# Head of a decoder layer on 8 cores: identity and shift matrices made on chip, a smaller second load, and the third mixing tile last

### What does this kernel compute?

```python
# x: (8, 256, 128), normalised over its last axis
x_last = jnp.concatenate([jnp.zeros_like(x[:, :1]), x[:, :-1]], axis=1)
b_a = x_last - x
xx = x + b_a * miu_x
h = jnp.tanh(xx @ A).reshape(5, B * T, 32)      # xx @ A is (8, 256, 160): a flat reshape
miu = jnp.einsum('smk,skc->smc', h, Bp).reshape(5, B, T, C) + lam
x5 = x[None] + b_a[None] * miu
w_in, k_in, v_in, r_in, g_in = (x5[0], x5[1], x5[2], x5[3], x5[4])
w = td_miu + jnp.tanh(w_in @ tdA) @ tdB
k = k_in @ Wk.T * jnp.exp(jnp.minimum(w, 0.0))
v = v_in @ Wv.T
r = r_in @ Wr.T
g = jnp.tanh(g_in @ Wg1) @ Wg2
y = wkv6(r, k, v, w, u)                          # recurrence over the 256 tokens
```

### What was edited?

`xmix` becomes `first`: two mixing tiles, the small columns, and one column per tile that says which row has a predecessor. `early` becomes the own rows, A and the third mixing tile. GpSimd makes the identity (a memset and a select); VectorE makes the shift matrix from it, one operation per mixing tile. One of the 13 products on a constant is dropped. TensorE's register load of the turn and its arithmetic move ahead of the first transpose. The third mixing tile is normalised, transposed and mixed later, around the W slot's product, and its group's coefficients follow the W slot's input product; all five tanh of that group then stand behind the decay's tanh. The W slot's coefficients come from five products, one for each block, all onto the same 32 partitions, and one tanh of 32x260 replaces five of 32x52. The lists of indices and the waits follow from that.

```diff
@@ -50,7 +50,7 @@
 SLOTS = [(0, 1), (2, 3), (4,)]
 PROJECTED = [(0, 1), (1, 3), (3, NS)]
 
-LN_MIX, LN_OWN, LN_X, LN_F = 0, MT, MT + NK, MT + 2 * NK
+LN_MIX, LN_OWN, LN_X, LN_F = (0, 1, 2 + NK), 2, MT + NK, MT + 2 * NK
 NLN = MT + 3 * NK
 
 
...
@@ -62,7 +62,8 @@
     return out, at
 
 
-EARLY, NEARLY = _offsets((("ident", P), ("shift", NS * SRC), ("A", NS * LR), ("cols", 12), ("own", NK * C)))
+FIRST, NFIRST = _offsets((("mix0", C), ("mix1", C), ("follows", MT), ("cols", 12)))
+EARLY, NEARLY = _offsets((("own", NK * C), ("A", NS * LR), ("mix2", C)))
 BLOCK = (0, 1, 1, 2, 2)
 COPY = (0, 0, 1, 0, 1)
 PROJ, NPROJ = _offsets((("bp", 2 * C), ("tdA", C), ("WkT", C), ("tdB", C), ("WrT", C)))
...
@@ -104,10 +105,13 @@
         ps = stack.enter_context(nc.psum_tensor("ps", [P, 8 * 512], F32))
         bank = [ps[:, i * 512:(i + 1) * 512] for i in range(8)]
 
-        xmix = sb("xmix", [P, MT, C])
+        first = sb("first", [P, NFIRST])
         early = sb("early", [P, NEARLY])
         EA = {n: early[:, o:o + w] for n, (o, w) in EARLY.items()}
-        ident, shift, A = EA["ident"], EA["shift"], EA["A"]
+        EA.update({n: first[:, o:o + w] for n, (o, w) in FIRST.items()})
+        eye = sb("eye", [P, P])
+        ident, A = eye[:], EA["A"]
+        shift = sb("shift", [P, NS * SRC])
         col = {n: EA["cols"][:, i:i + 1] for n, i in COL.items()}
         turn = EA["cols"][0:1, 11:12].bitcast(I32)
         xnat = EA["own"].rearrange("p (k c) -> p k c", k=NK)
...
@@ -252,6 +257,8 @@
         MIU = [bank[b][:, 0:S] for b in (0, 1, 7, 5, 7)]
         MIXED = (W_, R_, K_, G_, V_)
         HB = (7, 2, 5)
+        MIX_T = (bank[0], bank[1], bank[5])
+        MIX_D = (bank[3], bank[4], bank[5][:, S:])
         Y = (4, 5)
         OT = ((2, 3), (4, 5))
         FIN = (6, 4)
...
@@ -319,6 +326,9 @@
             g = nc.gpsimd
             g.memset(neghalf[:], -0.5).then_inc(init_p, 1)
             g.memset(xT[:, 0:1], 0.0).then_inc(init_p, 1)
+            g.memset(eye[:], 1.0).then_inc(ones_done, 1)
+            pool.wait_ge(ones_done, 1)
+            g.affine_select(eye[:], eye[:], [[-1, P]], ALU.is_equal, 0.0, base=0, channel_multiplier=1).then_inc(ident_done, 1)
             g.memset(hT[:], 0.0).then_inc(init_p, 1)
 
             def norm_rstd(n, first, tiles):
...
@@ -328,9 +338,10 @@
                 g.tensor_tensor(rstd[:, t], ve[:, t], neghalf[:, t], ALU.pow).then_inc(ln_rstd, 1)
 
             pool.wait_ge(init_p, 3)
-            norm_rstd(0, LN_MIX, 1)
-            norm_rstd(1, LN_MIX + 1, MT - 1)
+            for k in range(2):
+                norm_rstd(k, LN_MIX[k], 1)
             norm_rstd(2, LN_OWN, NK)
+            norm_rstd(3, LN_MIX[2], 1)
 
 
             pool.wait_ge(dec_done, 1)
...
@@ -386,11 +397,10 @@
             act.preload_act_table(ACT.Exp)
 
             act.wait_ge(init_p, 3)
-            for k in range(MT):
+            def transposed(k):
                 act.wait_ge(mix_pe, k + 1)
                 n = len(SLOTS[k]) * ROWS
-                a.activation(xmT[:, k, 0:n], bank[k][:, 0:n], ACT.Copy).then_inc(mixT_done, 1)
-
+                a.activation(xmT[:, k, 0:n], MIX_T[k][:, 0:n], ACT.Copy).then_inc(mixT_done, 1)
 
             def tanh_of(q, blocks=range(NS)):
                 s0, s1 = PROJECTED[q]
...
@@ -402,12 +412,16 @@
                 if NS - 1 in blocks:
                     last.then_inc(h_done, 1)
 
-            tanh_of(0)
+            transposed(0)
+            transposed(1)
+            act.wait_ge(h_pe, 1)
+            a.activation(hT[0:LR, 0, :].rearrange("m (t i) -> m i t", i=NS), bank[HB[0]][0:LR, 0:NS * SRC].rearrange("m (i t) -> m i t", i=NS),
+                         ACT.Tanh).then_inc(h_done, 1)
             tanh_of(1)
-            tanh_of(2, range(2))
+            transposed(2)
             act.wait_ge(w1_pe, 1)
             a.activation(w1[:], bank[3][:, 0:S], ACT.Tanh).then_inc(w1_done, 1)
-            tanh_of(2, range(2, NS))
+            tanh_of(2)
             act.wait_ge(w2_pe, 1)
             a.activation(dec[:], bank[3][:, S:2 * S], ACT.Exp, bias=col["td_miu"]).then_inc(dec_done, 1)
 
...
@@ -556,21 +570,28 @@
             v.memset(rp[:], 0.0).then_inc(init_v, 1)
             v.memset(at[:], 0.0).then_inc(init_v, 1)
             own = lambda t: xnat[:, t, :]
-            mix = lambda t: xmix[:, t, :]
-            dve.wait_ge(d_xmix, 16)
-
-            row_stats(LN_MIX, mix(0))
-            row_stats(LN_MIX + 1, mix(1))
-            mean_variance(LN_MIX)
-            row_stats(LN_MIX + 2, mix(2))
-            with_eps(LN_MIX, 1)
-            for t in range(1, MT):
-                mean_variance(LN_MIX + t)
-            with_eps(LN_MIX + 1, MT - 1)
-            normed(0, LN_MIX, 1, mix)
+
+            def build_shift(k):
+
+                n = len(SLOTS[k])
+                rows = ident[:, 0:n * ROWS].rearrange("p (s q) -> p s q", s=n)
+                dst = shift[:, SLOTS[k][0] * SRC:(SLOTS[k][-1] + 1) * SRC].rearrange("p (s q) -> p s q", s=n)
+                v.scalar_tensor_tensor(dst, rows[:, :, 0:SRC], EA["follows"][:, k:k + 1], rows[:, :, 1:], ALU.mult, ALU.subtract).then_inc(shift_done, 1)
+
+            dve.wait_ge(d_first, 16)
+
+            for k in range(2):
+                row_stats(LN_MIX[k], EA[f"mix{k}"])
+            for k in range(2):
+                mean_variance(LN_MIX[k])
+                with_eps(LN_MIX[k], 1)
+            dve.wait_ge(ident_done, 1)
+            build_shift(0)
+            normed(0, LN_MIX[0], 1, lambda t: EA["mix0"])
+            build_shift(1)
             dve.wait_ge(d_early, 16)
             moments(LN_OWN, NK, own)
-            normed(1, LN_MIX + 1, MT - 1, lambda t: mix(1 + t))
+            normed(1, LN_MIX[1], 1, lambda t: EA["mix1"])
 
             def mix_input(k):
 
...
@@ -578,13 +599,16 @@
                 dve.wait_ge(mixT_done, k + 1)
                 n = len(slots)
                 per_slot = lambda ap: ap.rearrange("p (s q) -> p s q", s=n)
-                v.scalar_tensor_tensor(per_slot(xx[:, slots[0] * SRC:(slots[-1] + 1) * SRC]), per_slot(bank[3 + k][:, 0:n * SRC]),
+                v.scalar_tensor_tensor(per_slot(xx[:, slots[0] * SRC:(slots[-1] + 1) * SRC]), per_slot(MIX_D[k][:, 0:n * SRC]),
                                        col["miu_x"], per_slot(xmT[:, k, 0:n * ROWS])[:, :, 1:], ALU.mult, ALU.add).then_inc(xx_done, 1)
 
             mix_input(0)
+            row_stats(LN_MIX[2], EA["mix2"])
             normed(2, LN_OWN, NK, own)
             mix_input(1)
-            mix_input(2)
+            mean_variance(LN_MIX[2])
+            with_eps(LN_MIX[2], 1)
+            build_shift(2)
 
             dve.wait_ge(own_pe, 1)
             v.tensor_copy(xT[:, 1:], bank[6][:, 0:S]).then_inc(own_done, 1)
...
@@ -593,6 +617,7 @@
             v.tensor_tensor(dx[:], xT[:, 0:S], xT[:, 1:], ALU.subtract).then_inc(dx_done, 1)
 
             dve.wait_ge(dx_done, 1)
+            normed(3, LN_MIX[2], 1, lambda t: EA["mix2"])
 
             def mix_in(p):
                 dve.wait_ge(miu_pe, MIXED.index(p) + 1)
...
@@ -603,6 +628,7 @@
                 v.tensor_tensor(x5[:, p], mixed[:, p], xT[:, 1:], ALU.add).then_inc(x5_dve, 1)
 
             mix_in(W_)
+            mix_input(2)
             mix_in(R_)
             mix_in(K_)
 
...
@@ -901,17 +927,31 @@
                     t.matmul(bank[b][:, 0:width], junk[:].to_broadcast([P, P]), junk[:].to_broadcast([P, width]), start=True, stop=True)
 
             pe.wait_ge(junk_done, 1)
-            warm(13, 7)
+            warm(12, 7)
+            pe.wait_ge(d_first, 16)
+            turn0 = pe.value_load(turn, min_val=0, max_val=NS - 1)
+            turns = [(turn0 + s * (B * S % NS)) % NS for s in ORDER]
+            pe.wait_ge(ident_done, 1)
+
+            def mix_rows(k):
+                slots = SLOTS[k]
+                pe.wait_ge(ln_xn, LN_MIX[k] + 1)
+                t.transpose(MIX_T[k][:, 0:P], xn[:, LN_MIX[k], :], ident)
+                c = slice(slots[0] * SRC, (slots[-1] + 1) * SRC)
+                pe.wait_ge(shift_done, k + 1)
+                t.matmul(MIX_D[k][:, 0:len(slots) * SRC], xn[:, LN_MIX[k], :], shift[:, c], start=True, stop=True).then_inc(mix_pe, 1)
+
+            mix_rows(0)
+            mix_rows(1)
             pe.wait_ge(d_early, 16)
 
-            for k, slots in enumerate(SLOTS):
-                pe.wait_ge(ln_xn, k + 1)
-                t.transpose(bank[k][:, 0:P], xn[:, LN_MIX + k, :], ident)
-                c = slice(slots[0] * SRC, (slots[-1] + 1) * SRC)
-                t.matmul(bank[3 + k][:, 0:len(slots) * SRC], xn[:, LN_MIX + k, :], shift[:, c], start=True, stop=True).then_inc(mix_pe, 1)
-                if k == 0:
-                    turn0 = pe.value_load(turn, min_val=0, max_val=NS - 1)
-                    turns = [(turn0 + s * (B * S % NS)) % NS for s in ORDER]
+            def coefficients_by_residue(q):
+
+                s0, s1 = PROJECTED[q]
+                pe.wait_ge(xx_done, s1 // 2 + 1)
+                for i in range(NS):
```

(42 more changed lines are left out.)

### What does the profiler show before the change?

The page is one execution under the profiler, slowest core; times in us unless marked ns, Lnnn a source line. Parts: engine busy times, 40 slices in busy tenths (PEclk is TensorE's granted clock), DMA queues, the critical chain, the costliest instruction groups (busy, mean ns, idle before and its releaser), DMA issues.

```text
span 63.6 us, 1306 instructions; the slowest of 8 cores (63.0 to 63.6 us)
## 1 busy us (share of the span) xinstructions
PE 58.6 (92%) x392; PEld 47.8 (75%) x393; DVE 46.0 (72%) x177; ACT 34.9 (55%) x106; POOL 26.5 (42%) x54
## 2 busy tenths in 40 slices
PE   4999799998969999999999997999999999999940
PEld 1333589785567978867579946999999999999930
DVE  4273993297999893899765565699999994958960
ACT  5200189998209999416996803199234948584200
POOL 6243400004936777389406660000000999986000
PEclk9999999999999999999999999999999999999999
DMA  0696499999999970000000000000000000000002
GB/s 0 177 196 238 113 191 205 267 250 296 298 313 325 368 302 20 0 0 0 5 0 0 0 0 10 0 0 0 0 0 0 0 0 15 0 0 0 0 0 82
DMA packets 2023, 5.84 MB, mean 92 GB/s; under 512 B 224, under 2 KB 608, under 8 KB 2016
## 3 DMA queue, kind: packets, MB, share of 16 engines
q1 hardware_dynamic: 2016, 5.76, 31.9%
HBM read 5.63 MB, written 0.13 MB: 91 GB/s over the span
## 4 chain that ended last, share of the span: by engine, by line
PE 79%; DMA 8%; DVE 6%; issue 2%; SPq 1%; ACT 0%; DVEq 0%
PE ps L1138 13%; DMA early<-in_early 8%; PE ps L970 6%; PE ps L1128 6%; PE ps L1127 6%; PE ps L1126 6%; PE ps L1095 5%; PE ps L901 3%; PE ps L1079 3%; PE ps L1087 3%; PE ps L1065 3%; PE ps L934 2%; PE ps L976 2%; PE ps L1053 1%; PE ps L1018 1%
## 5 line engine op out<-in xcount | busy, mean ns | idle before, releaser
L358 POOL TENSOR_TENSOR wl<-wffn,wh 128x256 fp32r<-128x256 f32 x15 | 10.6, 735 | 13.9 <-DVE r_tw L826 11.0
L1138 PE MATMUL ps<-wffn,aa 128*128 128x128 f32 x72 | 10.5, 276 | 0.0
L515 ACT ACTIVATE sg<-ps 128x256 f32<-128x256 f32 x16 | 5.9, 384 | 7.1 <-PE ps L1128 7.0
L1126 PE MATMUL ps<-xfh,wh 128*128 128x256 f32 x30 | 9.6, 319 | 0.0
L1138 PEld LDWEIGHTS ps<-wffn,aa 128*128 128x128 f32 x72 | 9.3, 192 | 0.2 <-DVE aa L847 0.2
L901 PE MATMUL ps<-junk 128*128 128x512 bf16 x21 | 7.8, 535 | 1.0 <-DVE junk L555 0.9
L1128 PE MATMUL ps<-xfh,wl 128*128 128x256 f32 x30 | 8.5, 285 | 0.0
L1127 PE MATMUL ps<-xfl,wh 128*128 128x256 f32 x30 | 8.5, 282 | 0.0
L847 DVE TENSOR_TENSOR aa<-sg,ps 128x256 f32<-128x256 f32 (+1 forms) x17 | 6.7, 398 | 1.3 <-PE ps L1138 0.7
L864 DVE SCALAR_TENSOR_TENSOR xtok<-ps,r_tw,xtok 128x128 f32<-128x128 f32 x20 | 6.0, 343 | 0.8 <-PE ps L1138 0.8
L901 PEld LDWEIGHTS ps<-junk 128*128 128x128 bf16 x22 | 2.7, 126 | 4.6 <-issue 3.0
(11 more groups left out here) (192 smaller groups left out, 124.3 us busy)
## 6 DMA issues: line engine op xcount, KB each, us to landing
wffn<-in_wffn SPq DMA_DIRECT2D x6, 576.0 KB, 11.5
early<-in_early SPq DMA_DIRECT2D x1, 408.0 KB, 5.0
proj<-in_proj SPq DMA_DIRECT2D x1, 384.0 KB, 5.5
post<-in_post SPq DMA_DIRECT2D x1, 352.0 KB, 5.8
gproj<-in_gproj SPq DMA_DIRECT2D x1, 280.0 KB, 4.0
ctxT<-in_ctxT SPq DMA_DIRECT2D x1, 256.0 KB, 6.0
xmix<-in_x_mix SPq DMA_DIRECT2D x1, 192.0 KB, 2.4
ints<-in_ints SPq DMA_DIRECT2D x1, 168.0 KB, 2.8
```

The lines of the kernel that those rows point to most:

```text
L358: g.tensor_tensor(wl[:, e - WHOLE], wffn[:, e, 0:2 * C], wh[:, e - WHOLE].bitcast(F32), ALU.subtract).then_inc(wl_done, 1)
L515: a.activation(sg[:, e % DEPTH, :], gate, ACT.Silu).then_inc(sg_done, 1)
L1126: t.matmul(dst, hi, xfh[:], start=True, stop=False)
L1138: last = t.matmul(y_at(e, h), aa[:, e % DEPTH, tile(h)], wffn[:, e, 2 * C:3 * C], start=e <= E, stop=e != E)
```

### What were the times without the change?

| | |
|---|---|
| time, median of 3 runs | 66.05 us (65.54 to 67.8) |
| time of the profiled execution | 65.39 us |
| its span on the slowest core | 63.6 us (63.0 to 63.6 over the cores) |
| granted TensorE clock | 1.0 in every slice of that core |
| TensorE, VectorE, ScalarE, GpSimd busy | 92%, 72%, 55%, 42% |
| first load (`xmix`) | 192 KB, 2.4 us from issue to landing |
| second load (`early`) | 408 KB, 5.0 us |
| third load (`proj`) | 384 KB, 5.5 us |
| chain that ended last, by engine | TensorE 79%, DMA 8%, VectorE 6% |

### What was predicted before the run?

It took the second load, then TensorE without a gap to the first level at 14.99 us, as the bound; gains and give-backs summed to -0.3 to +0.2 us there and at the end, giving 65.9 us, range 65.1 to 66.7 us.

### Did it help?

New time over old: 1.0106, so slower.

| | before | after |
|---|---|---|
| time, median | 65.64 us (10 runs) | 66.34 us (10 runs) |
| ratio to before | | 1.0106, 95% interval 1.0084 to 1.0128 |
| span, slowest core | 63.6 us | 64.6 us |
| time of the profiled execution | 65.39 us | 66.34 us |
| granted TensorE clock, slowest core | 1.0 | 1.0 |

The change makes the kernel 1.06% slower, 0.70 us. That is within 2%, but clear of the noise and on the other side of the forecast, which put its likeliest case 0.15 us under the 66.05 us of before. One of the ten runs before, 67.8 us, was taken in a slower state of the chip and is left out of the ratio; it was also one of the three runs behind the 66.05 us.

The account below looks back on a forecast made before the run.

Parts of the forecast that it names:

- likeliest case: Whole kernel: 65.9 us; 6% for faster by over 2%, 90% for within 2%, 4% for slower.
- the sum of this stretch: W input product (11.3 to 11.8 us) to first level (14.7 to 15.2 us), with third group's coefficients 0.44 us, tanh 1.5 us.
- The sum ahead of it: Up to the W input product: 0.4 us gained, 0.3 to 0.6 and 0.2 us given back, start at 11.3 to 11.8 us.
- The gain at the head: Start of kernel: second load 1.3 us earlier, near 4.8 us; TensorE freed near 6.0 us by one warm-up product fewer, some 0.4 us gained.
- The wait for the third tile: Ahead of the W product, TensorE waits for the third tile's normalisation: 0.2 us given back.
- The five products: W slot on TensorE: five products in place of two, each 0.22 us or less for two passes, 0.3 to 0.6 us in all.
- the single tanh was off the chain: W slot on ScalarE: the single tanh saves four of 0.3 us, off TensorE's chain, which came to the W product with little wait.
- The way to slower that was named: Ahead of TensorE's first transpose: late on-chip identity or register load, 0.5 us there and the exponential delayed too, 66.8 us.

### Why was the prediction wrong?

The prediction gave 65.9 us, likeliest slightly faster, with 65.1 to 66.7 us around it and 90% on a change within 2%. The kernel took 66.34 us against 65.64 us. The time lies in the range and within 2%; the direction was forecast wrong. The 65.9 us was meant as 0.15 us under before, whose median of three runs was 66.05 us; of ten it is 65.64 us.

**The main cause: the third group's work was moved into the one stretch that had no room.** The third group is the V and G slots: its mixing tile, its coefficient products on TensorE and its five tanh on ScalarE. From the W input product (mixed W slot times the decay's first matrix) to the first level of the recurrence every core needed 3.39 us before and 3.99 us after, and this 0.60 us is most of the measured 0.70 us. With the third group back in its old place and everything else of the change kept, the stretch was 3.39 us and the time 65.69 us against 65.68 us of before; with only the order of the work changed, on the old loads, the stretch was 4.04 us and the kernel took 66.52 us, 0.84 us more than before. 0.40 us of the 0.60 is TensorE's, the third group's coefficient products ahead of those for R and K; 0.20 us is ScalarE's, whose five tanh (1.62 us) and then exponential and copies of r run almost without a gap until the first level. With three of the tanh left out the stretch was 3.79 us.

**The step that failed was the sum of this stretch.** The prediction named both the third group's coefficient products there (0.44 us) and its tanh (1.5 us), and then put the first level at 14.7 to 15.2 us, with the W input product at 11.3 to 11.8 us. That is 3.4 us between them. By the chains of waits of the slowest cores it was 3.23 us before (11.76 to 14.99 us) and 3.82 us after (11.95 to 15.77 us): the prediction added 0.17 us where 0.59 us came. The 0.44 us alone, put onto the 3.23 us, would have placed the first level at 15.0 to 15.5 us, about where it was or later, and ScalarE's share comes on top. The decay's exponential was put at 13.6 to 14.0 us, 2.2 to 2.3 us behind the W input product; it came at 14.49 us, 2.54 us behind. Nor did TensorE run without a gap up to the first level before, as the prediction read it: by its trace it waited 0.16 us for VectorE's k there.

**The sum ahead of it does not come out either.** The prediction's terms were 0.4 us gained at the head, 0.3 to 0.6 us given back for five products in place of two, and 0.2 us for a wait. Added to the 11.76 us of before they put the W input product at 11.9 to 12.2 us, and not at the stated 11.3 to 11.8 us; it came at 11.95 us. With 3.23 us and 0.44 us behind it the first level would have stood at 15.5 to 15.8 us. It came at 15.77 us. So the terms, added as they were named, already forecast a slower kernel. That they meet the measured figure is in part luck, as the single terms were off, as follows.

**The gain at the head.** The landing of the second load was forecast well (1.3 us earlier; 1.15 us by the median of the cores), though not by its working: at the rate named, 600 KB by 6.15 us, the 408 KB that are left would have landed at 4.2 us, not 4.8 us. The limits on the use of the earlier load were named too few. The prediction took the first normalised tile for ready by 5.1 us and only the warm-up products for a limit, near 6.4 us before (5.71 us from 0.93 us on is 6.64 us by the profile's modelled end, and the next product started at 6.45 us). On the slowest core the first load landed at 3.79 us, and from its statistics to those of the own rows VectorE needs 2.0 us on every core (statistics, a wait for GpSimd's power, normalising, the two shift matrices), so the own rows start at 5.28 us in the median, 0.7 us after their load. Before, the same distance was never under 1.80 us, on the two cores whose second load was there first. On two other cores of the changed kernel the 12 warm-up products run until 6.28 us and are what the chain of waits follows there. Both floors lie at about the same place, and which one counts was read from the traces, not tried. And the own rows' earlier start, 0.43 us, did not reach the W input product: from VectorE's first statistics on the second load to that product it is 5.95 us or more in place of 5.43 us, with the third tile late or early.

**The wait for the third tile was mis-sized.** It was put at 0.2 us. VectorE normalises the tile (0.36 us) only when the difference of neighbours is done, and TensorE idles 0.55 us for it. From the copy of the transposed x to the W input product it is 3.00 us, against 2.55 us before and 2.65 us with the same order on the old loads, where the tile is normalised early: so by these two kernels, which differ in their loads and matrices too, the late normalising costs 0.35 us and the new order 0.10 us. Counted from VectorE's first statistics, on the slowest core, the W input product came at the same distance with the third tile late (7.96 us) and early (7.98 us), as with the tile early VectorE is held up ahead of the copy of x.

**The five products were put at 0.3 to 0.6 us extra and cost nothing that can be measured.** In the chain they take 0.59 us for all ten pieces (a float32 product runs as two), 0.059 us a piece; the two products of 128 columns in the same place take 0.37 and 0.22 us, 0.59 us as well, 0.15 us a piece with the start of the first and 0.11 us in the second. The price of 0.22 us for two passes was that of weights of 128 columns. The Trainium skill, "TensorE: Matmul & The Clock Gate", section "LDWEIGHTS (loading the stationary operand)", says that the time of a weight load goes with its columns and not with its rows; by that a quarter of the columns should cost about a quarter, an estimate. The trace agrees in direction and not in size: 0.11 us a piece at 128 columns and 0.059 us at 32, with 52 columns streamed in both, and 192 and 110 ns for the weight loads alone.

**That the single tanh was off the chain was right.** One tanh of 32x260 takes 0.64 us and five of 32x52 take 0.25 us each; without the single tanh and the five products the kernel took 65.64 us, with them 65.69 us, no difference that can be measured.

**The way to slower that was named was not the one that happened.** The prediction named a late on-chip identity or register load. The identity was done at 1.43 us, 0.20 us for the memset and 0.29 us for the select, far ahead of its first use at 4.8 us, and with both kept and the third group moved back the kernel was as fast as before.

### What carries over to other kernels?

A piece of work that is off the critical path has slack in its old place and none in general: before moving it behind something urgent, read who has idle time in the stretch that receives it, and add the moved term to that stretch's own sum instead of to the total. Then add the named terms once more: here they contradicted the total. A stretch between two instructions that is equal on all cores to 0.02 us is a far sharper measure than the kernel's time, as the landing of the loads moves from one execution to the next.

A load that lands 1.15 us earlier gives only as much as the engine that uses it is free earlier. Here VectorE, which works in order, came to it 0.43 us earlier, and as the way from there to the W input product grew by 0.52 us or more, nothing of it was left.

### What did the runs show of the hardware?

The first load shrank from 192 to 135.5 KB, and its data were in use at 3.35 us before and 3.28 us after in the median of the cores, though between 2.97 and 3.82 us from core to core of one execution. The second load, 408 to 272 KB, came 1.15 us earlier. So fewer bytes in the first of several loads that are issued 0.4 to 0.5 us apart bought 0.07 us, less than its spread.

The warm-up products did not all take the same time. On the slowest core of the changed kernel the 12 took 4.40 us, and on two others 5.30 us; before, the 13 took between 4.50 and 5.73 us, and the prediction had its 5.71 us from a core near the upper end. On the slowest core of the changed kernel the third to the ninth weight load follow at 0.43 us each, and the last three stand within 0.54 us; on core 2, one of the two others, the twelfth still stands 0.43 us behind the eleventh. First the slowest core, then core 2:

```profile
4.34 0.54 PEld L927 LDWEIGHTS ps<-junk 128*128 128x128 bf16 x3 [0.25 <-issue]
```

```profile
0.98 5.30 PE L927 MATMUL ps<-junk 128*128 128x512 bf16 x12 [0.98 <-DVE junk L569]
...
5.22 0.15 PEld L927 LDWEIGHTS ps<-junk 128*128 128x128 bf16 x1 [0.28 <-issue]
```

512 columns in 0.43 us are 1.2 columns a nanosecond. The last three loads last 0.10 us each, so they start 0.22 us apart: 2.3 columns a nanosecond. That is what a rise from 1.2 to 2.4 GHz would give, earlier on one core than on another after the same work. But the profile gives a granted clock of 1.0 for the slow products too, so the rise itself is argued and not shown.
